# Half-tile sums and scalings, engines chosen task by task, and a new order, in an eight-core kernel of causal and local attention

### Which function is being tuned?

```python
x = x + layernorm(causal_attention(layernorm(x)))   # 16 query heads, 4 key groups, head size 8
x = x + layernorm(local_layers(layernorm(x)))       # two layers, each as below
# one local layer: 8 heads of 64, windows of 64 keys and the 64 before them
h = shift_token(x)
q, k, v = split(h @ wqkv)
q, k = l2norm(q) * qs, l2norm(k) * ksc
q, k = rotary_xpos(q, k)               # q * cos * scale + rotate_half(q) * sin * scale
x = x + softmax(masked(8 * q @ k.T)) @ v @ wo
h = layernorm(shift_token(x)) * lg + lb
a, g = split(h @ w1 + b1)
x = x + (a * gelu(g)) @ w2 + b2
```

### Which lines change?

`rope_add` and `scale` are split into a half for q and a half for k (`n` from 0 to 7 instead of `i` from 0 to 3), and `turn_q` and `turn_k` each wait for their own half. Thirteen kinds of tasks get a second name with `_v` that VectorE walks: copies out of PSUM (p, o, q, k, v and five of the causal part), `rope_add`, `scale` and `weigh`. `pass_p` and an unused `warm` go. `h` and `low` signal each half of the tokens on a semaphore of its own. The order is replaced as a whole. In it VectorE has 4 of the 32 half sums, 7 of the 32 half scalings, 12 of the 32 weightings, and in the local layers 14 copies of p (8 before), 6 of o, 5 of q, 2 of k and 5 of v; in the causal part it has 9 copies that ScalarE had.

```diff
 ORDER = """
-causal_variance:0:0:0 causal_x_turn:0:0:0:s0 causal_center:0:0:0:s1 causal_variance:0:0:1 causal_x_turn:0:0:1:s2 causal_seed:0:0:1
...
+causal_x_turn:0:0:0:s0 causal_center:0:0:0:s1 causal_x_turn:0:0:1:s2 causal_variance:0:0:0 causal_seed:0:0:0 causal_copy_w:0:0:0
...
+        by = lambda *key: key if key in plan.places else (key[0] + ON_VECTOR,) + key[1:]
+        on_vector = lambda *key: by(*key) != key
...
+        def until(eng, made, *key):
+            eng.wait_ge(made[on_vector(*key)], plan.count(*by(*key)))
+        def add_crossed(eng, l, b, n):
+            i, which = divmod(n, 2)
+            until_read(eng, "project_qk", i, l, b)
+            eng.tensor_tensor(qk[b][:, i, which], qk[b][:, i, which], crossed_of(i, l, b)[:, which], ALU.add).then_inc(
+                roped[on_vector("rope_add", n, l, b)], 1)
+        def scale_heads(eng, l, b, n):
+            i, which = divmod(n, 2)
+            until(eng, roped, "rope_add", n, l, b)
+            eng.wait_ge(dve_step, plan.steps_done("newton", 0, l, b))
+            a = qk[b][:, i, which].rearrange("p (h d) -> p h d", d=DH)
+            at = n * HEADS
+            factor = rs[b][:, at:at + HEADS].rearrange("p (h a) -> p h a", a=1).to_broadcast([P, HEADS, DH])
+            eng.tensor_tensor(a, a, factor, ALU.mult).then_inc(scaled[on_vector("scale", n, l, b)], 1)
+        def weigh_head(eng, l, b, h):
...
-            def rope_add(l, b, i):
-                until_read(pool, "project_qk", i, l, b)
-                pool.tensor_tensor(qk[b][:, i], qk[b][:, i], crossed_of(i, l, b), ALU.add).then_inc(roped, 1)
-            def scale(l, b, i):
...
+            def rope_add(l, b, n):
+                add_crossed(pool, l, b, n)
+            def scale(l, b, n):
+                scale_heads(pool, l, b, n)
             def weigh(l, b, h):
...
+                weigh_head(pool, l, b, h)
...
-                wait(dve, roped, n - CROSSED_SLOTS)
+                if n > CROSSED_SLOTS:
+                    _, _, *of = plan.nth("rope", n - CROSSED_SLOTS)
+                    for which in range(2):
+                        until(dve, roped, "rope_add", 2 * plan.nth("rope", n - CROSSED_SLOTS)[1] + which, *of)
...
+            def passed(dst, *key):
+                bank, read = to_read(dve, *key)
+                dve.tensor_copy(dst, bank).then_inc(read, 1)
+            def copy_p_v(l, b, h):
+                passed(pT[b][:, h % 4, :], "p_turn", h, l, b)
...
+            def rope_add_v(l, b, n):
+                add_crossed(dve, l, b, n)
+            def scale_v(l, b, n):
+                scale_heads(dve, l, b, n)
+            def weigh_v(l, b, h):
+                weigh_head(dve, l, b, h)
...
             def turn_q(l, b, i):
-                pe.wait_ge(scaled, plan.count("scale", i, l, b))
+                until(pe, scaled, "scale", 2 * i, l, b)
...
             def turn_k(l, b, i):
-                pe.wait_ge(scaled, plan.count("scale", i, l, b))
+                until(pe, scaled, "scale", 2 * i + 1, l, b)
...
             def p_turn(l, b, h):
-                pe.wait_ge(weighed, plan.count("weigh", h, l, b))
+                until(pe, weighed, "weigh", h, l, b)
```

More of the change, by code:

```diff
@@ L61 @@
 CROSSED_SLOTS = 2
+ON_VECTOR = "_v"
 FFN_W1 = PAIRS * D
@@ new lines @@
+causal_rope_sin:1:0:0 causal_rope_cos:0:0:0 causal_rope_add:0:0:0 causal_pack:0:0:0 causal_project:0:0:1:s1 causal_rope_cos:1:0:0
+causal_rope_add:1:0:0 causal_pack:1:0:0 causal_project:1:0:1:s2 causal_add_bias:1:0:1 causal_k_turn:0:0:0:s3
+causal_q_turn:0:0:0:s0 causal_add_bias:0:0:1 causal_q_turn:2:0:0:s2 causal_q_turn:3:0:0:s1 causal_rope_sin:1:0:1
+causal_copy_q_v:0:0:0 causal_q_turn:1:0:0:s0 causal_copy_k:0:0:0 causal_rope_sin:0:0:1 causal_rope_cos:1:0:1 causal_rope_add:1:0:1
+causal_pack:1:0:1 causal_copy_q:3:0:0 causal_copy_q:1:0:0 causal_copy_q:2:0:0 causal_scores:6:0:0:pa causal_row_max:6:0:0
@@ new lines @@
+causal_scores:9:0:0:pb causal_q_turn:1:0:1:s3 causal_q_turn:3:0:1:s1 causal_copy_v:0:0:0 causal_rope_cos:0:0:1
+causal_scores:3:0:0:pa causal_q_turn:0:0:1:s0 causal_row_max:9:0:0 causal_scores:7:0:0:pb causal_row_max:3:0:0
+causal_q_turn:2:0:1:s2 causal_copy_q:2:0:1 causal_copy_q:1:0:1 causal_copy_q:0:0:1 split_high:0:0:0 causal_row_max:7:0:0
+causal_copy_q:3:0:1 causal_scores:2:0:0:pa causal_scores:0:0:0:pb causal_rope_add:0:0:1 causal_row_max:2:0:0 causal_pack:0:0:1
+causal_scores:1:0:0:pa causal_row_max:0:0:0 causal_k_turn:0:0:1:s2 causal_scores:8:0:0:pb causal_row_max:1:0:0
@@ new lines @@
+causal_row_max:8:0:0 ffn_shift:0:1:0:s3 causal_scores:10:0:0:pa causal_copy_k:0:0:1 causal_max_turn:0:0:0:s0
+causal_scores:12:0:0:pb causal_row_max:10:0:0 causal_copy_max:0:0:0 causal_scores:13:0:0:pa ffn_gain:0:1:0 causal_row_max:12:0:0
+causal_row_max:13:0:0 causal_scores_t:6:0:0:s1 causal_scores_t:5:0:0:s2 causal_exp:6:0:0 causal_scores_t:3:0:0:s0
+causal_scores_t:2:0:0:s3 causal_exp:2:0:0 causal_exp:5:0:0 causal_scores_t:8:0:0:s1 causal_scores:21:0:0:pb
+causal_scores_t:1:0:0:s3 causal_scores:11:0:0:pa causal_exp:1:0:0 causal_exp:3:0:0 causal_row_max:21:0:0 causal_scores_t:0:0:0:s2
@@ new lines @@
+causal_scores_t:9:0:0:s3 causal_exp:0:0:0 causal_row_max:11:0:0 causal_select:6:0:0 causal_select:2:0:0 causal_copy_v:0:0:1
+causal_select:1:0:0 causal_scores:17:0:0:pb causal_scores_t:7:0:0:s0 causal_row_max:17:0:0 causal_exp:8:0:0
+causal_max_turn:1:0:0:s2 causal_select:8:0:0 causal_select:3:0:0 causal_select:0:0:0 causal_scores_t:4:0:0:s1 causal_exp:7:0:0
+causal_copy_max_v:1:0:0 causal_exp:4:0:0 causal_exp:9:0:0 causal_select:4:0:0 causal_select:9:0:0 causal_scores:16:0:0:pa
+causal_row_max:16:0:0 causal_select:7:0:0 causal_scores:14:0:0:pb causal_select:5:0:0 causal_row_max:14:0:0 causal_values:0:0:0:s0
@@ new lines @@
+causal_scores_t:12:0:0:s1 causal_scores:5:0:0:pa causal_scores_t:11:0:0:s2 causal_values:1:0:0 causal_scores:15:0:0:pb
+causal_values:2:0:0 tables:0:1:0 causal_exp:12:0:0 causal_exp:11:0:0 causal_select:11:0:0 causal_row_max:15:0:0
+causal_scores_t:10:0:0:s3 causal_scores_t:18:0:0:s1 causal_values:3:0:0 split_high:0:1:0 causal_exp:10:0:0 causal_row_max:5:0:0
+causal_copy_o_v:0:0:0 causal_scores:4:0:0:pb causal_scores_t:13:0:0:s2 causal_scores_t:17:0:0:s3 causal_exp:18:0:0
+causal_exp:13:0:0 causal_row_max:4:0:0 causal_scores_t:14:0:0:s1 causal_scores_t:19:0:0:s0 causal_scores:12:0:1:pa
@@ new lines @@
+causal_exp:23:0:0 causal_select:23:0:0 causal_scores_t:16:0:0:s3 causal_row_max:2:0:1 causal_exp:16:0:0 causal_scores:18:0:0:pa
+causal_exp:20:0:0 causal_scores_t:21:0:0:s2 causal_values:6:0:0 causal_select:15:0:0 causal_row_max:18:0:0 causal_select:16:0:0
+causal_scores:20:0:0:pb causal_row_max:20:0:0 causal_scores_t:28:0:0:s3 causal_values:5:0:0 causal_scores_t:29:0:0:s0
+causal_scores:5:0:1:pa causal_row_max:5:0:1 causal_values:7:0:0 causal_scores:1:0:1:pb causal_copy_o_v:1:0:0 causal_exp:21:0:0
@@ new lines @@
+causal_scores:19:0:0:pa causal_exp:29:0:0 causal_exp:28:0:0 causal_scores_t:26:0:0:s2 causal_scores_t:25:0:0:s0
+causal_scores_t:27:0:0:s3 causal_scores_t:24:0:0:s1 causal_exp:26:0:0 causal_select:26:0:0 causal_row_max:19:0:0
+causal_row_max:1:0:1 causal_scores:9:0:1:pa causal_exp:25:0:0 causal_exp:24:0:0 causal_select:21:0:0 causal_select:25:0:0
+causal_select:24:0:0 causal_row_max:9:0:1 causal_max_turn:3:0:0:s2 causal_scores_t:22:0:0:s0 causal_exp:22:0:0
+causal_copy_max:3:0:0 causal_exp:27:0:0 causal_select:22:0:0 causal_select:29:0:0 causal_select:20:0:0 causal_select:27:0:0
@@ new lines @@
+causal_scores:8:0:1:pb causal_o_turn:1:0:0:s1 causal_scores:0:0:1:pa causal_divide:1:0:0 causal_values:8:0:0:s0
+causal_scores_t:32:0:0:s2 causal_select:28:0:0 causal_values:10:0:0 causal_scores_t:33:0:0:s3 causal_exp:32:0:0
+causal_scores_t:31:0:0:s1 causal_exp:33:0:0 causal_scores_t:38:0:0:s2 causal_row_max:0:0:1 split_low:0:0:0 causal_row_max:8:0:1
+causal_scores:15:0:1:pa causal_row_max:15:0:1 causal_exp:31:0:0 causal_o_turn:0:0:0:s3 causal_divide:0:0:0 causal_exp:38:0:0
+causal_scores_t:30:0:0:s1 causal_values:9:0:0 causal_select:38:0:0 causal_exp:30:0:0 causal_select:30:0:0 causal_select:31:0:0
@@ new lines @@
+causal_scores:7:0:1:pb causal_values:11:0:0 causal_row_max:7:0:1 causal_copy_o:2:0:0 causal_scores_t:36:0:0:s2
+causal_scores_t:35:0:0:s1 causal_exp:36:0:0 causal_exp:35:0:0 causal_select:36:0:0 causal_select:33:0:0 causal_select:32:0:0
+tables:0:0:0 causal_scores_t:37:0:0:s3 causal_select:35:0:0 causal_max_turn:0:0:1:s0 causal_scores:11:0:1:pa
+causal_scores_t:34:0:0:s2 causal_exp:37:0:0 causal_select:37:0:0 causal_copy_max:0:0:1 causal_scores:16:0:1:pb causal_exp:34:0:0
+causal_select:34:0:0 causal_values:12:0:0:s1 causal_scores_t:39:0:0:s3 causal_exp:39:0:0 causal_o_turn:2:0:0:s0
@@ new lines @@
+causal_scores:10:0:1:pa causal_attn_turn:0:0:0:s2 causal_exp:6:0:1 causal_copy_attn:0:0:0 causal_scores_t:5:0:1:s0
+causal_scores_t:3:0:1:s3 causal_exp:5:0:1 causal_select:8:0:1 causal_select:6:0:1 causal_scores_t:2:0:1:s1 causal_row_max:10:0:1
```

(121 more changed lines are left out.)

223 lines of the change are left out of this document (56 added, 167 removed).

### What did one profiled run look like?

How to read it: one execution, slowest core, us unless ns; L and a number is a source line. 1 busy time by engine, 2 the same in 40 slices (tenths; PEclk the granted TensorE clock), 3 DMA queues, 4 the chain that set the end, 5 groups by cost and what they waited for, 6 DMA issues and landing times.

```text
span 328.4 us, 6610 instructions; the slowest of 8 cores (324.2 to 328.4 us)
## 1 busy us (share of the span) xinstructions
PE 277.6 (85%) x2428; PEld 189.3 (58%) x2438; DVE 234.8 (72%) x503; ACT 203.7 (62%) x552; POOL 152.9 (47%) x253
## 2 busy tenths in 40 slices
PE   2659999999999986687877999989698789999980
PEld 1647766556756554555654776445475567675650
DVE  3599987787896988866981663789989543364556
ACT  1242867555779852587469995354376699986420
POOL 6040054355454898505788642005796975340000
PEclk9969999999999999799999999999789799999996
DMA  4893000000000000040004000000000810000002
GB/s 105 262 218 134 0 4 0 2 0 2 0 3 0 3 0 0 2 113 0 3 2 114 3 2 0 2 0 0 0 0 3 184 43 4 2 3 0 0 2 64
DMA packets 4831, 10.50 MB, mean 32 GB/s; under 512 B 448, under 2 KB 3264, under 8 KB 4544
## 3 DMA queue, kind: packets, MB, share of 16 engines
q1 hardware_dynamic: 4800, 10.08, 11.9%
HBM read 5.88 MB, written 0.52 MB: 20 GB/s over the span
## 4 chain that ended last, share of the span: by engine, by line
PE 48%; DVE 27%; ACT 11%; issue 5%; POOL 2%; DVEq 0%; ACTq 0%
PE psum L1133 6%; PE psum L1155 5%; ACT local_own L758 5%; DVE local_own L962 4%; PE psum L1310 4%; PE psum L1168 4%; PE psum L1283 4%; DVE ss L947 4%; PE psum L1076 3%; PE psum L1292 3%; PE psum L1271 3%; PE psum L1261 3%; DVE crossed_qk L964 2%; DVE crossed_qk L963 2%; PE psum L1136 2%
## 5 line engine op out<-in xcount | busy, mean ns | idle before, releaser
L691 ACT ACTIVATE causal_own<-psum 128x512 f32<-128x512 f32 x80 | 43.8, 609 | 20.1 <-PE psum L1155 20.1
L883 DVE TENSOR_REDUCE causal_own<-psum 128x2 f32<-128x768 f32 (+3 forms) x44 | 48.6, 1124 | 10.3 <-PE psum L1136 9.4
L619 POOL TENSOR_TENSOR local_own<-local_own,crossed_qk 128x1024 f32<-128x1024 f32 x16 | 38.2, 2387 | 32.7 <-DVE crossed_qk L964 32.7
L633 POOL TENSOR_TENSOR local_own<-local_own,rden 128x512 f32<-128x512 f32 x32 | 34.0, 1085 | 36.4 <-DVE rden L988 36.3
L758 ACT ACTIVATE local_own<-psum,neg_max 128x128 f32<-128x128 f32 x128 | 46.6, 419 | 1.7 <-DVE neg_max L976 1.3
L570 POOL TENSOR_TENSOR idle<-idle 128x1 f32<-128x1 f32 x80 | 17.9, 224 | 49.9 <-ACT causal_own L691 49.7
L628 POOL TENSOR_TENSOR local_own<-local_own,rs 128x1024 f32<-128x1024 f32 x16 | 30.3, 1914 | 6.8 <-DVE rs L338 6.5
L758 ACT ACTIVATION_READ_ACCUMULATOR local_own<-psum,neg_max 128x1 f32 x128 | 32.5, 257 | 0.0
L1155 PE MATMUL psum<-causal_qmT,causal_kT 128*128 128x256 f32 (+3 forms) x128 | 31.9, 348 | 0.2 <-ACT causal_own L691 0.2
L1213 PE MATMUL psum<-w_high,h_high 128*128 128x512 f32 x48 | 23.5, 490 | 9.1 <-DVE h_low L943 4.6
L1133 PE MATMUL psum<-causal_kT,causal_qT 128*128 128x384 f32 (+3 forms) x128 | 30.6, 347 | 0.3 <-DVE causal_own L883 0.3
(11 more groups left out here) (145 smaller groups left out, 589.7 us busy)
## 6 DMA issues: line engine op xcount, KB each, us to landing
local_own<-local_own SPq DMA_DIRECT2D x4, 512.0 KB, 4.4
ffn<-local_ffn SPq DMA_DIRECT2D x2, 793.5 KB, 14.3
w_raw<-local_w SPq DMA_DIRECT2D x2, 768.0 KB, 11.6
local_own<-local_own SPq DMA_DIRECT2D x4, 384.0 KB, 5.7
tabs<-tab SPq DMA_DIRECT2D x2, 512.0 KB, 14.0
x<-x SPq DMA_DIRECT2D x2, 256.0 KB, 5.3
out<-local_own SPq DMA_DIRECT2D x4, 128.0 KB, 1.9
cos<-cos SPq DMA_DIRECT2D x1, 320.0 KB, 6.7
```

The source lines that it names most:

```text
L619: pool.tensor_tensor(qk[b][:, i], qk[b][:, i], crossed_of(i, l, b), ALU.add).then_inc(roped, 1)
L633: pool.tensor_tensor(probs[b][:, h % 4], probs[b][:, h % 4], rden[b][:, h, :].rearrange("p (i a) -> p i a", a=1).to_broadcast([P, TT, P]), ...
L691: act.activation(probs_c[b][:, f % SLOTS], bank, ACT.Exp, scale=SCALE1).then_inc(read, 1)
L883: dve.tensor_reduce(qpack[b][:, i, js[0]:js[-1] + 1, two, NEG_MAX].rearrange("p j g -> p g j"), bank[:, :, 0:len(js) * w].rearrange("p g ( ...
```

### How fast was the old version?

| | before |
|---|---|
| median of 3 runs | 330.26 us |
| the profiled execution's own time | 330.1 us |
| its span on the slowest core (cores 324.2 to 328.4) | 328.4 us |
| TensorE (PE) busy | 277.6 us, 85% |
| VectorE (DVE) busy | 234.8 us, 72% |
| ScalarE (ACT) busy | 203.7 us, 62% |
| GpSimd (POOL) busy | 152.9 us, 47% |

### Faster or slower?

The kernel now needs 3.0% less time.

The changed kernel takes 320.89 us (median of 4 runs, 319.94 to 321.25); the kernel before took 330.19 us in the same comparison. The ratio is 0.9702, with a 95% interval of 0.9672 to 0.9731: 9.3 us less. The slowest core of the profiled execution has a span of 319.5 us instead of 328.4.

What follows compares the result with a forecast made beforehand. The bounding engine was taken to change by stage: TensorE in mid causal attention, VectorE's order in layer 2's q and k stretch. 3 + 1.5 + 2 - 2 = 4.5 us, rounded up to 5, gave 325.3 us, range 317 to 332.5.

Steps and rivals of the forecast that it cites:

- the largest term of the sum: Layer q and k stretches: half sums and scalings let first transposes start earlier; about 3 of 4.5 us waiting should go.
- the relief of ScalarE: ScalarE, with some thirty copies fewer, lets both sequences' exponentials follow more closely: about 2 us, the least certain term.
- TensorE bounds the middle of the causal part: Middle of causal attention: TensorE busy 29.70 of 30 us, so moving a copy between engines saves almost nothing.
- VectorE sets the pace: Second layer's q and k rotation and scaling: VectorE busy 23.58 of 25 us, TensorE 21.02, so VectorE's order decides.
- Weightings on VectorE save 1.5 us: Head weightings: two in a row on GpSimd held the chain 3.45 us; one on VectorE saves about 1.5 us.
- VectorE does a 128x512 operation for 0.60 us and loses 2 us in all: VectorE gains over 30 us of work at 0.60 us or more each, mostly in idle time; 2 us charged.
- The new order's better overlap at the end of the causal part: End of the causal part: the new order overlaps better, the reason for rounding 4.5 us up to 5.
- The strongest way to the other side: VectorE, full around 225 to 250 us, delays rotations, row maxima, reciprocals: 6 us net, 333 us; slower by over 0.5%: 0.18.

### Why the direction was right and the size was not

The forecast was 325.3 us, 5 us faster, in a range of 317 to 332.5. The time is 320.89 us: the right way and inside the range, but nearly twice as far. The right sign is in part luck: the largest term of the sum brought nothing by itself, and undoing others costs more than was counted for them.

The main cause: the new order and the moves to VectorE belong together, and together they take 8.6 us of idle time from TensorE on the slowest core (50.8 to 42.2 us) at the same 277 us of work; by the medians of the eight cores it is 47.2 to 41.6 us, and 2.9 us less work. Neither part does it alone. With half tiles in every case, the old order with the old engines took 329.97 us, the old order with the new engines 348.55, the new order with the old engines 343.17, and both new 320.89; TensorE's idle time on the slowest core was 52.1, 65.6, 58.6 and 42.2 us. Not settled is whether an order made anew for the old engines would have gained as much, nor which part of the new order counts: the order was only changed as a whole.

The step that failed is the sum: it priced halves, moves and order one by one and added them. Its largest term, 3 us for halves that end TensorE's wait for the scalings sooner, was wrong: halves alone gained nothing, and in the new kernel the wait is 4.3 us instead of 4.5. Its 2 us for the relief of ScalarE was too small: undoing it in the new kernel costs 8.1 us. And its parts depend on each other: +13.2 us for the new order alone and +18.6 us for the new engines alone, taken from 329.97, against -9.1 us for both.

Point by point:

- *TensorE bounds the middle of the causal part, where little can be saved.* This held. It was busy 29.70 of 30 us from 60 to 90 us and is busy 29.98 now; on the slowest core its idle time up to the factors of layer 1's first sequence did not fall (17.6 and 18.1 us).
- *Where q and k of layer 2 are rotated and scaled, VectorE sets the pace.* This fits: from the `result` of the first sequence, which ends layer 1, to the factors of layer 2's second sequence VectorE is busy 37.8 us in both kernels, and the stretch shrank by only 1.3 us, from 41.4 to 40.1.
- *Half tiles and a shared scaling of q and k save about 3 us, since the first transposes start earlier.* Wrong in mechanism and size. Half tiles alone changed nothing (ratio 1.0009, 0.9992 to 1.0025). TensorE's wait for scalings did not go from 4.5 to 1.5 us; it is 4.3 us in the new kernel, 2.6 for GpSimd and 1.7 for VectorE. What the halves on VectorE do is to make the new order possible: with these 4 half sums and 7 half scalings back on GpSimd that wait is 18.3 us and the kernel takes 331.79 us, 10.9 us more.
- *Weightings on VectorE save 1.5 us.* Not shown: with the 12 moved weightings put back on GpSimd as well as those 11 halves the kernel takes 333.09 us, 1.3 us more than with the halves alone back, near the 1.5, but the ranges of the two overlap.
- *The relief of ScalarE brings 2 us.* Mis-sized: with the copies assigned as before (33 more on ScalarE) the rest of the new kernel takes 329.03 us, 8.1 us more. From the factors of layer 1's second sequence to `result`, where most of layer 1's attention runs, it takes 48.9 to 49.0 us instead of 44.1. That fits the reason given, that the exponentials follow more closely, but no row shows that it is they.
- *VectorE does a 128x512 operation for 0.60 us and loses 2 us in all.* The price was wrong. The 0.60 us was read from an operation with one operand in PSUM. With both operands in SBUF, mostly with GpSimd at work beside it, the sums took 1.24, the scalings 1.40 and the weightings 0.84 us: 24.4 us for the 23 moved tasks instead of 13.8. The extra work in all was foreseen (over 30 us, 34.1 measured) and lies mostly in idle time. No run measures the charge by itself. The price is not what makes the old order lose 18.6 us with the same moves: there the 23 tasks took less, 18.4 us.
- *The new order's better overlap at the end of the causal part brings 0.5 us.* Too small, and not the order's alone. From the factors of layer 1's first sequence to those of its second the slowest core's TensorE idle time fell from 8.9 to 3.6 us. On the eight cores this stretch took 40.6 to 43.2 us before, 41.1 to 41.8 with the new order and the old engines, 39.8 to 40.6 with only the 11 halves of q and k back on GpSimd, and 36.2 to 36.3 in the new kernel. So the order brings nothing there without the moves.
- *The strongest way to the other side, a VectorE too full, at 333 us.* It exists: in the old order the same moves cost 18.6 us, and TensorE waits there for VectorE's weightings, scalings and copies. The new order avoids it.

### What carries over to other kernels?

An assignment to engines and a global order are one decision: moving tasks in a fixed order, or replacing the order for fixed engines, says little about both together. In a chain like sums, scalings, transposes, look at which engine's queue the next stage stands behind; spreading the queue over two engines shortened a wait of TensorE from 5.69 us to 0.89, even though four scalings on GpSimd then took 4.94 us instead of 4.05. Read the price of an operation from a row with its operands in the same memory and the same neighbour at work.

### What was not expected of the hardware?

VectorE and GpSimd can delay each other when both work from SBUF. In the kernel before, a VectorE operation on 128x4 values lasted 2.18 us beside GpSimd's sum instead of 0.17. In the new kernel two VectorE scalings beside four of GpSimd took 3.00 us, 1.50 each where one took 0.71 at the best; the four took 4.94 us, against 4.05 with VectorE's two back on GpSimd. Which of the two is held up differs: at 180.9 us of the new kernel VectorE's weighting, which started first, took 0.69 us and GpSimd's beside it 1.54 instead of 1.04.

Halving GpSimd's operation does not bound the wait to one half. In the new kernel a VectorE operation on 128x64 values that took 0.24 us elsewhere lasted 2.73 us. It began during a masking step of GpSimd (`AFFINE_SELECT`) and ended with the second of the two halves behind it (122.28 + 2.51 = 124.79 us):

```profile
121.91 0.41 POOL L633 TENSOR_SCALAR_AFFINE_SELECT causal_own<-causal_own 128x256 f32<-128x256 f32 x1
...
122.10 2.73 DVE L1001 TENSOR_SCALAR ss<-ss 128x64 f32<-128x64 f32 x1
...
122.28 2.51 POOL L529 TENSOR_TENSOR local_own<-local_own,crossed_qk 128x512 f32<-128x512 f32 x2
```

So here the wait went on over the ends of two GpSimd instructions, where a lock held for one instruction at a time would let it go at the first; the measured row decides. It is one place: at 244.35 us the same operation, begun during the first of two such halves, took 0.99 us and was done 1.18 us before the pair.

VectorE's product with the tables, which reads PSUM, took 1.21 to 1.23 us each of its 16 times in the new kernel, also beside GpSimd's work.
